# The borders between the first three groups of an attention layer, written as one list per engine

### What does this kernel compute?

```python
b, q_len, _ = latents.shape
hidden = jnp.concatenate([context, latents], axis=1)
q = (latents @ Wq.T).reshape(b, q_len, H, HD)
k = (hidden @ Wk.T).reshape(b, s_len, KV, HD)
v = (hidden @ Wv.T).reshape(b, s_len, KV, HD)
...
scores = jnp.einsum('bkgqd,bksd->bkgqs', q, k) * scale
attn = jax.nn.softmax(scores.astype(jnp.float32), axis=-1).astype(q.dtype)
out = jnp.einsum('bkgqs,bksd->bkgqd', attn, v)
out = out.reshape(b, H, q_len, HD).transpose(0, 2, 1, 3).reshape(b, q_len, H * HD)
return out @ Wo.T
...
x = x + jnp.tanh(g_xattn[0]) * _L0_xattn_ref(_layernorm(x, axis=-1), ctx_4096, L0_xattn_Wq, L0_xattn_Wk, L0_xattn_Wv, L0_xattn_Wo)
```

### Which lines change?

The three functions for groups 0, 1 and 2 become one per engine. At both borders between them the steps of the next group's first two batches are moved ahead of the last steps of the group before: on TensorE `scores(0, i+1)` ahead of `out_proj(5, i)`, `scores(1, i+1)` ahead of `out_proj(6, i)`, and the transposes of its first batch and a projection ahead of `out_proj(7, i)`. VectorE and ScalarE take the steps that belong to them in the matching places; GpSimd's order stays as it was. No step is added or left out. Left out of the diff below are the new name of the functions on each engine and the calls.

```diff
@@ -737,19 +737,17 @@
                     fillers(6, 0, only=1)
                     heads_out(5, 0)
                     fillers(7, 0, only=0)
+                    scores(0, 1)
                     out_proj(5, 0)
                     transposes(7, 0)
                     heads_out(6, 0)
                     fillers(7, 0, only=1)
+                    scores(1, 1)
                     out_proj(6, 0)
                     heads_out(7, 0)
-                    out_proj(7, 0)
-
-                def second_group():
-                    scores(0, 1)
-                    scores(1, 1)
                     transposes(0, 1)
                     fillers(0, 1, only=0)
+                    out_proj(7, 0)
                     fillers(1, 1, only=0)
                     heads_out(0, 1)
                     scores(2, 1)
...
@@ -788,19 +786,17 @@
                     heads_out(5, 1)
                     fillers(7, 1, only=0)
                     fillers(7, 1, only=1)
+                    scores(0, 2)
                     out_proj(5, 1)
                     transposes(7, 1)
                     heads_out(6, 1)
+                    fillers(0, 2, only=0)
+                    scores(1, 2)
                     out_proj(6, 1)
                     heads_out(7, 1)
-                    out_proj(7, 1)
-
-                def third_group():
-                    scores(0, 2)
-                    fillers(0, 2, only=0)
-                    scores(1, 2)
                     transposes(0, 2)
                     fillers(0, 2, only=1)
+                    out_proj(7, 1)
                     heads_out(0, 2)
                     transposes(1, 2)
                     scores(2, 2)
...
@@ -1618,21 +1612,19 @@
                     ot_tail(5, 0)
                     pt_tail(6, 0)
                     evacuate(6, 1, 0)
+                    row_max(0, 1)
                     residual(5, 0)
                     evacuate(7, 0, 0)
+                    row_sum(0, 1)
                     ot_tail(6, 0)
                     pt_tail(7, 0)
+                    row_max(1, 1)
                     residual(6, 0)
                     ot_tail(7, 0)
                     evacuate(7, 1, 0)
-                    residual(7, 0)
-
-                def second_group():
-                    row_max(0, 1)
-                    row_sum(0, 1)
-                    row_max(1, 1)
                     row_sum(1, 1)
                     pt_tail(0, 1)
+                    residual(7, 0)
                     evacuate(0, 0, 1)
                     evacuate(1, 0, 1)
                     ot_tail(0, 1)
...
@@ -1675,20 +1667,18 @@
                     ot_tail(5, 1)
                     row_sum(7, 1)
                     evacuate(7, 0, 1)
+                    row_max(0, 2)
                     residual(5, 1)
                     evacuate(7, 1, 1)
                     ot_tail(6, 1)
+                    row_sum(0, 2)
                     pt_tail(7, 1)
                     residual(6, 1)
+                    row_max(1, 2)
                     ot_tail(7, 1)
-                    residual(7, 1)
-
-                def third_group():
-                    row_max(0, 2)
-                    row_sum(0, 2)
-                    row_max(1, 2)
                     pt_tail(0, 2)
                     row_sum(1, 2)
+                    residual(7, 1)
                     evacuate(0, 0, 2)
                     ot_tail(0, 2)
                     row_max(2, 2)
...
@@ -2618,13 +2606,11 @@
                     head(6, 1, 0)
                     pt_head(6, 0)
                     head(7, 0, 0)
+                    exps(0, 1)
                     o_head(6, 0)
                     pt_head(7, 0)
                     head(7, 1, 0)
                     o_head(7, 0)
-
-                def second_group():
-                    exps(0, 1)
                     exps(1, 1)
                     pt_head(0, 1)
                     head(0, 0, 1)
...
@@ -2669,13 +2655,11 @@
                     exps(7, 1)
                     head(7, 0, 1)
                     head(7, 1, 1)
+                    exps(0, 2)
                     o_head(6, 1)
                     pt_head(7, 1)
+                    head(0, 0, 2)
                     o_head(7, 1)
-
-                def third_group():
-                    exps(0, 2)
-                    head(0, 0, 2)
                     pt_head(0, 2)
                     exps(1, 2)
                     head(0, 1, 2)
...
```

More of the change, by code:

```diff
@@ L696, in out_proj, with three_groups @@
                     mm.then_inc(L.s_y, 1)
-                def first_group():
+                def three_groups():
                     scores(0, 0)
@@ L908, in groups @@
                     if L.packed:
-                        first_group()
-                        second_group()
-                        third_group()
+                        three_groups()
                     else:
```

### What does the profiler show before the change?

How to read it: one execution, slowest core, us unless ns; L and a number is a source line. 1 busy time by engine, 2 the same in 40 slices (tenths; PEclk the granted TensorE clock), 3 DMA queues, 4 the chain that set the end, 5 groups by cost and what they waited for, 6 DMA issues and landing times.

```text
span 1822.7 us, 27501 instructions
## 1 busy us (share of the span) xinstructions
PE 1762.1 (97%) x8776; PEld 1443.0 (79%) x8776; DVE 1214.2 (67%) x2204; ACT 858.3 (47%) x2451; POOL 968.8 (53%) x806
## 2 busy tenths in 40 slices
PE   4998989999999999999999999999999999999999
PEld 3786868777778888888888877878888888888887
DVE  6565656587886666666666676776666666666685
ACT  3464646563544444444444544343544444444451
POOL 2031314256666656567575664484665656756561
PEclk9998999999999999999999998999999999999999
DMA  5010101011101101011010101110111101101101
GB/s 205 7 35 1 41 6 39 12 57 53 53 18 53 35 29 46 17 52 35 23 46 29 46 28 30 41 41 18 52 35 29 46 15 53 35 23 46 30 18 47
DMA packets 36853, 69.47 MB, mean 38 GB/s; under 512 B 4362, under 2 KB 5130, under 8 KB 36658
## 3 DMA queue, kind: packets, MB, share of 16 engines
q1 hardware_dynamic: 36786, 68.61, 12.8%
HBM read 66.50 MB, written 2.10 MB: 38 GB/s over the span
## 4 chain that ended last, share of the span: by engine, by line
PE 89%; DVE 5%; ACT 2%; issue 2%; POOL 1%; DMA 0%; SPq 0%; POOLq 0%; ACTq 0%; DVEq 0%
PE ps L440 27%; PE ps L442 26%; PE ps L441 26%; PE ps L671 4%; PE ps L652 3%; PE ps L582 1%; PE ps L613 1%; ACT probs L2530 1%; DVE negmax L1528 1%; POOL probs L3286 1%; DVE ot_lo L1561 1%; ACT ot_hi L2551 0%; DVE ot_lo L1556 0%; POOL rope_a L3268 0%; DVE pt_loL L1550 0%
## 5 line engine op out<-in xcount | busy, mean ns | idle before, releaser
L3286 POOL TENSOR_TENSOR probs<-probs,rsums 128x512 f32<-128x512 f32 (+1 forms) x160 | 194.6, 1216 | 310.3 <-DVE rsums L1546 310.2
L3268 POOL TENSOR_TENSOR rope_a<-rope_a,rope_b 128x512 f32<-128x512 f32 x160 | 206.9, 1293 | 155.0 <-DVE rope_b L1521 154.8
L440 PE MATMUL ps<-wo_hiL,ot_hi 128*128 128x512 f32 x608 | 250.2, 411 | 12.0 <-DVE ot_lo L1561 11.0
L440 PE MATMUL ps<-xt_hi,wq_hiL 128*128 128x512 f32 x608 | 243.0, 400 | 0.3 <-DVE xt_lo L1457 0.2
L442 PE MATMUL ps<-wo_hiL,ot_lo 128*128 128x512 f32 x608 | 242.0, 398 | 0.0
L441 PE MATMUL ps<-wo_loL,ot_hi 128*128 128x512 f32 x608 | 242.0, 398 | 0.0
L442 PE MATMUL ps<-xt_hi,wq_loL 128*128 128x512 f32 x608 | 238.0, 391 | 0.0
L441 PE MATMUL ps<-xt_lo,wq_hiL 128*128 128x512 f32 x608 | 237.0, 390 | 0.0
L2530 ACT ACTIVATE probs<-ps,negmax 128x128 f32<-128x128 f32 x512 | 181.7, 372 | 88.3 <-DVE negmax L1528 88.2
L2547 ACT CAST ot_hi<-ps 128x512 fp32r<-128x512 f32 (+1 forms) x160 | 90.6, 566 | 264.4 <-PE ps L442 264.0
L3280 POOL TENSOR_TENSOR q_loL<-rope_a,q_hiL 128x512 fp32r<-128x512 f32 x128 | 164.6, 1296 | 28.2 <-ACT q_hiL L2517 28.2
(11 more groups left out here) (231 smaller groups left out, 4257.8 us busy)
## 6 DMA issues: line engine op xcount, KB each, us to landing
raw<-in_L_proj SPq DMA_DIRECT2D x108, 256.0 KB, 2.7
raw<-in_L_out SPq DMA_DIRECT2D x76, 256.0 KB, 2.7
raw<-in_F_w SPq DMA_DIRECT2D x16, 256.0 KB, 2.8
x<-in_x SPq DMA_DIRECT2D x8, 256.0 KB, 4.6
ct_raw<-in_ctx_t SPq DMA_DIRECT2D x4, 512.0 KB, 6.6
cn_raw<-in_ctx SPq DMA_DIRECT2D x8, 256.0 KB, 9.0
out<-x SPq DMA_DIRECT2D x8, 256.0 KB, 2.0
raw<-in_L_kv SPq DMA_DIRECT2D x6, 256.0 KB, 2.8
```

What stands on the lines that cost most here:

```text
L440: pe.matmul(dst, l_hi, r_hi, start=start, stop=False)
L3268: gp.tensor_tensor(rope_a[:, a], rope_a[:, a], rope_b[:], ALU.add).then_inc(L.s_rsum, 1)
L3286: gp.tensor_tensor(pv, pv, rsums[:, b % 2].unsqueeze(2).to_broadcast([P, GH, L.keys]), ALU.mult).then_inc(L.s_p, 1)
```

### How fast was the old version?

| | |
|---|---|
| time, median of 3 runs | 1823.49 us (1823.09 to 1826.12) |
| the profiled execution | 1824.5 us, its span 1822.7 us, granted clock 0.989 |
| TensorE (PE) busy | 1762.1 us, 97% |
| VectorE (DVE) busy | 1214.2 us, 67% |
| ScalarE (ACT) busy | 858.3 us, 47% |
| GpSimd (POOL) busy | 968.8 us, 53% |
| chain that ended last | PE 89%, DVE 5%, ACT 2%, issue 2%, POOL 1% |

### What happened to the run time?

Faster: a run takes 1.3% less time than it did.

The changed kernel took 1799.57 us (median of 4 runs, 1798.07 to 1802.1) against 1824.62 us (4 runs, 1823.09 to 1826.12): a ratio of 0.9865, 95% interval 0.9853 to 0.9877. By the ratio that is 24.6 us less (22.4 to 26.8).

What follows compares the result with a forecast made beforehand. The prediction took TensorE to bound the kernel. Border losses of 11.5 and 9.1 us make 20.6; with some expected to stay, about 19 us: 1823.5 - 19 = 1804.5 us, range 1800 to 1812 in 8 cases of 10.

Steps and rivals of the forecast that it cites:

- What bounds it: TensorE inside a group: no gap, 48.00 us busy in 48.00 at clock 1.00, so border waits lie on the end-setting path.
- The waits: TensorE at both borders: moved products fill idle time, including 2.85 us before last output products and 3.49 before second scores.
- The busy time: TensorE at full clock: first border's 24.47 busy us at 0.84 become about 20.6, second's 23.21 at 0.95 become 22.0.
- The reserve: New waits: at most 1 us from exponentials ahead of ScalarE's split, maybe another 1 us from Wo weights freed later.
- The sum: Both borders: 11.5 and 9.1 us lost, together 20.6 if every wait closes; some expected to stay, so about 19.
- The way to the other side: Late splits and late Wo weights cost each border over 10 us in new waits, ending at 1825 us; slower: chance 0.02.

### Why was the prediction right in kind and short in size?

**Main cause.** The change keeps TensorE fed over the two borders between the first three groups. The same work takes 25.03 us instead of 37.82 at the first border and 28.57 instead of 39.19 at the second, 23.4 us together, and the kernel went from 1824.6 to 1799.6 us. Of the 23.4 us, 15.5 are waits that closed, and 7.9 are busy time: matmuls that no longer run at half the clock behind a wait, and ends and restarts that no longer happen.

**What failed.** The forecast was 19 us less, with an end at 1804.5 and a range from 1800; measured were 24.6 us less and 1799.6. Two terms of the sum were mis-sized: the busy time won back (5.1 us forecast, 7.9 measured), of which the ends and restarts of the waits had been put at nothing, and a reserve of 1.6 us for new waits, of which none came.

**What bounds it: right.** The prediction took TensorE to be busy without a gap between the borders, so that what it loses there lies on the path that sets the end. With the new order at the first border alone, the work from the first transposes to the middle of the second group took 106.68 us against 119.68 before, so all of that border's gain was still there.

**The waits: right, 15.5 us.** The prediction's losses hold 7.58 and 7.89 us of idle time, and it expected the moved products to fill them. All of it closed: TensorE is busy for 19.42 us of 19.42 and 20.54 of 20.54, with the clock at 1.00. The Trainium skill, TensorE: Matmul & The Clock Gate, part 2, says that TensorE pulls weight loads ahead, while the matmuls themselves stay in program order. The trace agrees: an out block that waited 2.85 us held back the scores behind it in the list, and the waits closed when the lists were rewritten with no step added or left out.

**The busy time: mis-sized, 5.1 us forecast and 7.9 measured.** The prediction took all of it to be the clock and multiplied the busy time of a border by its mean granted clock (0.84 and 0.95). That mean also counts idle time, in which the clock was mostly still high (1.00, 0.76, 0.97 and 1.00 in the four long waits). These are stretches of the kernel before: the first long wait, the out block behind it, the second scores, and the out blocks behind the two waits of the second border (the first cut where its clock rises).

```profile
core 0: us, PE busy (x) PEld busy (x) DVE busy (x) ACT busy (x) POOL busy (x), PEclk, DMA share, GB/s
159.94:162.79 2.85, 0.00 (x1) 0.00 (x1) 1.44 (x5) 1.24 (x4) 0.00 (x0) 1.00 0.02 6
162.79:166.53 3.74, 3.74 (x9) 2.93 (x10) 1.35 (x2) 0.00 (x0) 0.00 (x0) 0.54 0.00 0
...
171.60:174.33 2.73, 2.73 (x12) 2.73 (x13) 0.16 (x1) 0.00 (x0) 1.89 (x1) 0.50 0.00 0
...
251.98:255.14 3.16, 3.16 (x8) 2.49 (x8) 1.20 (x1) 0.00 (x0) 0.00 (x0) 0.50 0.00 0
...
260.05:262.24 2.19, 2.19 (x9) 1.79 (x10) 0.00 (x0) 0.00 (x0) 0.00 (x0) 1.00 0.00 0
```

The clock is 1.00 in the first wait and 0.50 to 0.54 in the work behind the first three, that is 1.2 GHz for all or nearly all of it and not 2.4; behind the fourth it stayed at 1.00. The Trainium skill, TensorE: Matmul & The Clock Gate, part 1, has the same two levels for the clock gate. Block by block, against the same block at full clock, the lower clock cost 1.65 us (out block, 3.74 against 2.09), 1.29 (scores, 2.73 against 1.44), 0.76 (transposes, 1.56 against 0.80) and 0.43 (projection, 3.26 against 2.83) at the first border, and 1.58 (out block, 3.67 against 2.09) at the second: 5.7 us. So the mean alone made the clock's part 0.6 us too small. The other 2.2 us, which the prediction put at nothing, are the ends and restarts of ten waits of 0.12 to 3.49 us, about 0.2 us each: a matmul of 0.39 us takes its full time ahead of a wait, where the next one else starts 0.23 us after it, and the first one behind a wait delays the next by 0.34 us. That split is an estimate, worked out from the traces. What was measured by itself is the clock's part: with stand-in products in the four long waits, and nothing moved, the clock stayed at 1.00, the two borders became 4.3 us shorter (waits behind the quicker first border grew by 0.8) and the kernel took 7.5 us less (5.1 to 10.0). Of that, 1.6 us came off the border into the fourth group, where nothing had been filled.

**The reserve: wrong, about 1.6 us forecast and none measured.** The prediction held back up to 1 us for the exponentials that now stand ahead of the split of a head output on ScalarE, and another 1 us for Wo weights that come free later. ScalarE does wait 3.13 us ahead of that split, but both parts of it are ready at 158.86 us, and its output product is next in TensorE's list only at 159.57. So it was not needed, by 0.7 us. No output product of the next group waited for weights.

**The sum.** 15.5 + 5.1 - 1.6 made the forecast of 19 us; 15.5 + 7.9 is 23.4. The remaining 1.2 us to the 24.6 measured lie inside its interval (22.4 to 26.8), and no run assigns them. The two profiled executions differ by 22.4 us in span: the changed one came to the attention's first transposes 1.3 us later (90.26 against 88.93), ahead of everything that was changed.

**The way to the other side: did not happen.** Late splits and late weights were to open over 10 us of new waits a border. Over both borders TensorE is never idle.

**Which of the moves counts: both.** With the scores ahead and only the last output product of each group put back behind its head output, the kernel took 1812.5 us, ratio 0.9929 (0.9914 to 0.9944) to the kernel before: about half of the gain. One wait of 2.85 us a border came back, the out block behind it ran at a clock of 0.50 to 0.56, and a second wait of 0.8 to 1.2 us followed, because the second batch's exponentials wait for the first batch's transposes and hold up what follows them.

### What carries over to other kernels?

Where one pass of a pipelined loop meets the next, look for the chain that drains there, and interleave the two lists so that each of its waits has independent products in front of it; a block moved into a wait is worth the wait and the slow matmuls behind it. To size that, take the clock of the busy stretches right behind each wait and not the mean over wait and work, compare the same block at both clocks, and add the end and restart of each wait (about 0.2 us here, an estimate). An engine that waits ahead of the split it owes costs nothing while the consumer has other work in its list: compare when the split is ready (158.86 us here) with when its consumer's turn comes (159.57).

### What did the runs show of the hardware?

Equal waits were not followed by equal clocks. Behind eight waits of 2.85 or 3.49 us in three kernels (the one before, the one with the last output products put back, and the one with the new order at the first border alone) the clock was 0.50 to 0.56 seven times and 1.00 once. At the second border, left in its old order, the same work took 39.19 us in one trace and 42.09 in another, since one out block more and the head output behind the first ran at half the clock; what a border gives back is known no better than that. At the border into the fourth group, which no kernel here changed, all five traces have the same waits of about 1.05 and 0.5 us. From the end of the first of them, these stretches (scores, the second wait, transposes, a projection) took 7.49 us in the kernel before, 5.86 with the stand-in products at the first two borders, and 5.87 with the last output products put back:

```profile
351.95:359.44 7.49, 7.00 (x33) 6.06 (x34) 4.80 (x8) 4.92 (x13) 3.36 (x3) 0.77 0.15 35
```

```profile
347.41:353.27 5.86, 5.37 (x32) 4.66 (x33) 4.43 (x7) 4.64 (x12) 3.15 (x2) 1.00 0.17 45
```

```profile
342.20:348.07 5.87, 5.38 (x33) 4.64 (x33) 4.44 (x7) 4.65 (x12) 3.14 (x2) 1.00 0.19 45
```

The mean clock there is 0.77 in the first and 1.00 in the others, and the changed kernel and the one with the first border alone also had 0.77. So the same two short waits were followed by 1.6 us of slow matmuls in three traces and by none in two. The runs of one kernel spread by 3.0 to 5.3 us. In each of the three experiments and in the changed kernel the quickest run is also the one with the highest mean clock (1798.07 us at 0.995 against 1802.1 at 0.993 in the changed kernel, 1811.37 at 0.992 against 1815.93 at 0.990 with the first border alone), so the clock is likely part of that spread; no run was made to show it.
